# Attention with every head group's q stacked ahead of slot 0, and layer 0's key-side masks as selects after exp

### What does this kernel compute?

```python
q = (x @ Wq.T + bq); k = (x @ Wk.T + bk); v = (x @ Wv.T + bv)          # layer 0, split into heads
scores = einsum('bgkqd,bkld->bgkql', q, k) * SCALE
scores = where(causal, scores, -inf)
out = einsum('bgkql,bkld->bgkqd', softmax(scores), v)
x = x + out
...
q = rope(x @ Wq); k = rope(x @ Wk); v = x @ Wv                          # layer 1, its own half of the rows for q
x = x + attention(q, k, v) @ Wo
```

### What was edited?

Qst and qs have one buffer for each of the four head groups instead of three and two. The first stack is issued by two queues, SyncE and ScalarE, with k ahead of q. TensorE projects v right behind the first q and k, and only then q and k of the next group; groups 2 and 3 are projected in slot -1, and stacked by SyncE around the first maxima rows. In layer 1 the rotation's cosine product moves from GpSimd to VectorE, and k comes before q. In layer 0 the T turns have no mask matmuls: GpSimd sets the wrong side of each diagonal block to 0 in PT behind the exp, and the value product waits for that. The w3 maxima of the NF4 side work move from slot -1 to slot 0, their inverse and the two preparations and normalisations one slot later (slots 1 and 2).

```diff
-            select_p = False
+            select_p = rope is None
...
-                NQB = 3
-                Qst = [sb(ctx, n_(f"Qst{i}"), [P, HH, TQ], F16) for i in range(NQB)]
+                Qst = [sb(ctx, n_(f"Qst{i}"), [P, HH, TQ], F16) for i in range(NG)]
...
-                qs = [sb(ctx, n_(f"qs{i}"), [P, 2, TQ], F16) for i in range(2)]
+                q32, k32 = [sb(ctx, n_(f"q32_{i}"), [P, TQ]) for i in range(2)], sb(ctx, n_("k32"), [P, T])
+                qs = [sb(ctx, n_(f"qs{i}"), [P, 2, TQ], F16) for i in range(NG)]
...
-                uses = [("q", 0), ("k", 0), ("q", 1)] + ([("k", 1)] if NKG > 1 else [])
-                uses += [("v", i) for i in range(NKG)] + [("tm", 0, 0)]
+                first = [("q", 0), ("k", 0)] if NKG > 1 else [("k", 0), ("q", 0)]
+                uses = first + [("v", i) for i in range(NKG)] + [("q", 1)] + ([("k", 1)] if NKG > 1 else [])
+                uses += [("q", 2), ("q", 3), ("tm", 0, 0)]
...
+                def stack(e, g, f):
+
+                    if g == 0:
+                        e.wait_ge(s_init, N_INIT)
+                    if k_new(g):
+                        e.wait_ge(s_kd, g + 1)
+                        for r, k in enumerate(K_TERMS):
+                            to = Kst[g][64 * f + r * HD:64 * f + (r + 1) * HD, :, :]
+                            if NKG > 1:
+                                e.dma_start(to, ks[g][f * 64:(f + 1) * 64, k, :]).then_inc(s_stack[f][g], 16)
+                            else:
+
+                                for a in range(2):
+                                    e.dma_start(to[:, 2 * a:2 * a + 2, :], ks[g][a * 64 + f:(a + 1) * 64:2, k, :]).then_inc(s_stack[f][g], 16)
+                    e.wait_ge(s_qd, g + 1)
+                    for r, k in enumerate(Q_TERMS):
+                        e.dma_start(Qst[g][64 * f + r * HD:64 * f + (r + 1) * HD, :, :],
+                                    qs[g][f * 64:(f + 1) * 64, k, :]).then_inc(s_stack[f][g], 16)
...
-                        stack(0)
-                        stack(1)
+                        stack(sp, 0, 0)
+                        stack(sp, 1, 0)
+                        stack(sp, 1, 1)
                         side.sync(sp, -2)
                         for s in range(-1, NG):
+                            if s < 0:
+                                stack(sp, 2, 0)
+                                stack(sp, 2, 1)
                             if s >= 0:
                                 rows(s, 1)
                             if s + 1 < NG:
                                 rows(s + 1, 0)
-                            if 0 <= s and s + 2 < NG:
-                                stack(s + 2)
+                            if s < 0:
+                                stack(sp, 3, 0)
+                                stack(sp, 3, 1)
                             side.sync(sp, s)
...
+                        def low(g):
+
+                            pool.wait_ge(s_qb, g + 1)
+                            pool.tensor_tensor(qs[g][:, 1, :], q32[g % 2][:, :], qs[g][:, 0, :], ALU.subtract).then_inc(s_qd, 1)
...
-                        if rope is not None:
-                            cosine(0, s_qe, s_qd, s_qrc, q32, qr, cos_q)
-                            cosine(0, s_ke, s_kd, s_krc, k32, kr, cos_k)
-                            cosine(1, s_qe, s_qd, s_qrc, q32, qr, cos_q)
                         side.pool(pool, -2)
+                        low(2)
+                        low(3)
                         side.pool(pool, -1)
                         for s in range(NG):
-                            for hh in range(HH):
-                                for c in range(NCH):
-                                    if select_p:
+                            if select_p:
+                                for hh in range(HH):
+                                    for c in range(NCH):
                                         select(s, hh, c)
-                                    if hh * NCH + c == AT_OUT and s + 2 < NG and rope is not None:
-                                        cosine(s + 2, s_qe, s_qd, s_qrc, q32, qr, cos_q)
-                                    if hh * NCH + c == AT_HIGH and s + 2 < NG:
-                                        low(s + 2, s_qb, s_qd, q32, qs[s % 2])
                             side.pool(pool, s)
...
-                        for g in range(2):
-                            evac_q(g)
-                            if k_new(g):
-                                evac_k(g)
-                            high(g, s_q32, s_qb, q32, qs[g], -1)
-                            if k_new(g):
-                                high(g, s_k32, s_kb, k32, ks[g], -1)
+                        if NKG > 1:
+                            evac_q(0)
+                            evac_k(0)
+                        else:
+                            evac_k(0)
+                            evac_q(0)
+                        high_k(0)
+                        high_q(0)
+                        stack(act, 0, 1)
+                        evac_q(1)
+                        if NKG > 1:
+                            evac_k(1)
+                            high_k(1)
+                        high_q(1)
...
-                                    if n == AT_OUT and 0 <= s and s + 2 < NG:
-                                        evac_q(s + 2)
-                                    if n == AT_HIGH and 0 <= s and s + 2 < NG:
-                                        high(s + 2, s_q32, s_qb, q32, qs[s % 2], s)
+                                    if s == -1 and n in AT_QUERY:
+                                        evac_q(2 + AT_QUERY.index(n))
+                                        high_q(2 + AT_QUERY.index(n))
...
+                        def rotate(g, s_e, s_sw, s_rot, s_out, a, sw, cos_t, sin_t):
+
+                            link = Chain(dve, s_rot, 2 * g)
+                            dve.wait_ge(s_e, g + 1)
+                            link(dve.tensor_tensor(a[:, :], a[:, :], cos_t[:, :], ALU.mult), False)
                             dve.wait_ge(s_sw, 4 * (g + 1))
-                            dve.tensor_tensor(sw[:, :], sw[:, :], sin_t[:, :], ALU.mult).then_inc(s_rs, 1)
-                            dve.wait_ge(s_rc, g + 1)
-                            dve.wait_ge(s_rs, g + 1)
-                            dve.tensor_tensor(a[:, :], r[:, :], sw[:, :], ALU.add).then_inc(s_out, 1)
+                            link(dve.tensor_tensor(sw[:, :], sw[:, :], sin_t[:, :], ALU.mult))
+                            dve.tensor_tensor(a[:, :], a[:, :], sw[:, :], ALU.add).then_inc(s_out, 1)
...
-                        for g in range(2):
-                            if rope is not None:
-                                rotate(g, s_qsw, s_qrc, s_qrs, s_q32, q32, qr, qsw, sin_q)
-                                if k_new(g):
-                                    rotate(g, s_ksw, s_krc, s_krs, s_k32, k32, kr, ksw, sin_k)
-                            low(g, s_qb, s_qd, q32, qs[g])
-                            if k_new(g):
-                                low(g, s_kb, s_kd, k32, ks[g])
+                        rotate_k(0)
+                        rotate_q(0)
+                        low(0, s_kb, s_kd, k32, ks[0])
+                        low(0, s_qb, s_qd, q32[0], qs[0])
+                        for i in range(NKG):
+                            values(i)
+                        rotate_q(1)
+                        if NKG > 1:
+                            low(1, s_kb, s_kd, k32, ks[1])
+                        low(1, s_qb, s_qd, q32[1], qs[1])
...
-                                    if s == -1 and NKG > 1 and n == AT_OUT:
-                                        values(0)
+                                    if s == -1 and n in AT_QUERY:
+                                        rotate_q(2 + AT_QUERY.index(n))
...
-                            if s == -1:
-                                values(NKG - 1)
...
-                                                     Qst[g % NQB][rows, hh, kt * QSTEP:TQ], start=True, stop=select_p)
+                                                     Qst[g ][rows, hh, kt * QSTEP:TQ], start=True, stop=select_p)
                                 if not select_p:
                                     last = masked(to, at, mask_k, (0, QSTEP // 2, QSTEP // 2), (0, QSTEP, 0))
...
-                        def values_fill():
-
-                            v = itertools.chain(*[project_v(i) for i in range(NKG)])
+                        def queries():
+
+                            q = itertools.chain(project(2, 0), project(3, 0))
                             for n in range(SUB):
-                                do(v, (2, 1, 1)[n % 3] if NCH == 3 else 2)
+                                do(q, 3 if NCH == 3 else 4)
                                 if n == AT_BACK:
                                     max_t(0, 0)
                                 yield
@@ -869,7 +861,6 @@
...
```

(91 more changed lines are left out.)

66 lines of the change are left out of this document (25 added, 41 removed).

### What does the profiler show before the change?

One profiled execution on the slowest core, in us unless ns is written; L12 is line 12 of the kernel. 1 busy time (PEld: TensorE's weight loads), 2 busy tenths in 40 slices (PEclk: granted clock), 3 DMA queues, 4 the chain that ended last, 5 costly groups with the idle time before them and its releaser, 6 DMA issues. The chain is left out here.

```text
span 654.2 us, 9576 instructions; the slowest of 8 cores (639.8 to 654.2 us)
## 1 busy us (share of the span) xinstructions
PE 502.4 (77%) x3683; PEld 241.4 (37%) x3683; DVE 458.3 (70%) x729; ACT 266.9 (41%) x648; POOL 174.4 (27%) x147
## 2 busy tenths in 40 slices
PE   2675969789469778887887799997366668759997
PEld 1232424433224333333333344444133334324544
DVE  6159755665499999999999990262359469636656
ACT  4130625454506535653555366121525445712111
POOL 3500011000532244324422442011642547300000
PEclk9977868889769999899989998887666566798999
DMA  8520000000201111011100001000745404200000
GB/s 252 203 96 1 3 26 6 23 3 1 66 0 34 32 34 32 2 33 32 32 2 1 0 1 49 24 25 11 221 134 155 141 14 131 65 1 1 1 17 17
DMA packets 19694, 31.42 MB, mean 48 GB/s; under 512 B 3392, under 2 KB 9152, under 8 KB 19392
## 3 DMA queue, kind: packets, MB, share of 16 engines
q1 hardware_dynamic: 19648, 30.80, 15.1%
HBM read 26.63 MB, written 0.52 MB: 42 GB/s over the span
## 5 line engine op out<-in xcount | busy, mean ns | idle before, releaser
L1087 DVE TENSOR_SCALAR nf_over<-nf_vn 128x1536 f16<-128x1536 f32 x150 | 167.8, 1151 | 0.0
L1097 PE MATMUL score<-nf_over,nf_diag 128*128 128x512 f16 x450 | 116.6, 396 | 29.1 <-DVE nf_over L1087 25.8
L660 DVE TENSOR_REDUCE a_Mx<-score 128x2 f32<-128x256 f32 (+2 forms) x96 | 80.9, 864 | 53.1 <-PE score L791 52.8
L636 ACT ACTIVATE a_PT<-score 128x1024 f32<-128x1024 f32 (+2 forms) x80 | 64.5, 810 | 121.0 <-PE score L791 120.8
L1097 PEld LDWEIGHTS score<-nf_over,nf_diag 128*128 128x128 f16 x450 | 40.5, 101 | 91.7 <-DVE nf_over L1087 45.8
L805 PE MATMUL score<-a_Kst,a_Qst 48*128 48x128 f16 (+2 forms) x192 | 35.2, 373 | 37.8 <-DMA a_Kst<-a_ks 21.0
L1175 POOL TENSOR_TENSOR nf_dq_lo<-nf_dq,nf_dq_hi 128x1024 f16<-128x1024 f32 x11 | 27.4, 2490 | 91.0 <-ACT nf_dq_hi L1368 91.0
L819 PE MATMUL score<-a_Qst,a_Kst 50*128 50x128 f16 (+5 forms) x256 | 35.2, 306 | 19.8 <-DVE a_Mx L660 8.3
L835 PE MATMUL turn<-a_PT,a_V 128*32 128x128 f32 (+5 forms) x512 | 39.8, 425 | 0.7 <-DVE ao L708 0.7
L1363 ACT ACTIVATE nf_dq<-score,nf_am 128x64 f32<-128x64 f32 x176 | 37.2, 362 | 3.2 <-PEq L469 1.9
L1738 PE MATMUL score<-dq_unit,f_xt_hi 128*128 128x512 f16 (+1 forms) x128 | 35.2, 363 | 1.5 <-DVE f_xt_lo L1670 1.5
(11 more groups left out here) (221 smaller groups left out, 1071.9 us busy)
## 6 DMA issues: line engine op xcount, KB each, us to landing
nf_raw<-in_w SPq DMA_DIRECT2D x11, 512.0 KB, 3.7
dq_unit<-in_w SPq DMA_DIRECT2D x5, 1024.0 KB, 10.2
nf_w<-in_w SPq DMA_DIRECT2D x1, 2816.0 KB, 17.3
w_raw<-in_wqkv SPq DMA_DIRECT2D x4, 512.0 KB, 9.0
xres<-in_w SPq DMA_DIRECT2D x2, 1024.0 KB, 6.8
ao<-in_w SPq DMA_DIRECT2D x2, 1024.0 KB, 7.9
a_Qst<-a_qs SPq DMA_DIRECT2D x24, 64.0 KB, 2.6
nf_vn<-in_wqkv SPq DMA_DIRECT2D x4, 384.0 KB, 3.4
```

The costliest lines, as they stand in the source:

```text
L636: act.activation(PT[hh][:, :, chunk_at[c]:chunk_at[c] + chunk_n[c]], score[pair_of["T", s, hh, c]][:, :, 0:chunk_n[c]], ACT.Exp, scale=sca ...
L660: dve.tensor_reduce(Mx[:, u, :, e, qt], score[pair_of["S", g, hh, t]][:, :, s_at[qt]:s_at[qt] + KEYS * (qt + 1)], AX.X, ALU.max).then_inc( ...
L1087: dve.tensor_scalar(over[n % len(over)], unit.vn[i % 2][:, :], NF4_BOUNDS[k], NF4_STEPS[k][0], ALU.is_le if k < NF4.index(0.0) else ALU.is ...
L1097: prod = pe.matmul(self.bank(i, c)[:, :], self.diag[:, at + part, :], over[n % len(over)][:, c * 512:(c + 1) * 512], start=(k == 0 and par ...
```

### What were the times without the change?

| | before |
|---|---|
| median of 3 runs | 653.28 us (648.46 to 653.63) |
| the profiled execution | 656.0 us; span of its slowest core 654.2 us |
| busy in the span | TensorE 502.4 us (77%), VectorE 458.3 (70%), ScalarE 266.9 (41%), GpSimd 174.4 (27%) |
| granted clock of the cores | 0.854 to 0.896 |
| layer 0: first S turn, first exp | 41.1 us, 66.1 us |
| layer 1: first S turn, first exp | 480.3 us, 494.2 us |
| GpSimd select of 128x192 f32 | 0.35 us |

### Did it help?

Run time went down by 3.8%.

The changed kernel takes 626.68 us (median of 3 runs, 626.44 to 627.01) where the kernel before takes 653.28: a ratio of 0.9615 with a 95% interval of 0.9546 to 0.9684. Its profiled execution took 627.0 us, and the span of its slowest core is 625.2 us. One execution of an experiment (the late stacks) fell on a disturbed die and is left out of that kernel's median.

What follows compares the result with a forecast made beforehand. VectorE was taken to set the pace ahead of layer 0's slot 0, and TensorE to be nearly full in slots 0, 1 and 3. Terms -8 +1 -7 -1.5 -2 -5.7 -1 = -24 us gave about 629, stated as 631; range 618 to 644.

Steps and rivals of the forecast that it cites:

- a clock that might fall: Whole kernel: the clock may take some of the gain back, so 631 us was said instead of about 629.
- TensorE is nearly full in slots 0, 1 and 3, so what leaves it is time: Layer 0: TensorE busy 16.82 of 22, 24.24 of 32 and 25.61 of 28 us in slots 0, 1 and 3.
- Slot 1 of layer 0: Layer 0, slot 1: -7 us, with masks and q's projections (about 5 us over slots 0 and 1) off TensorE.
- Slot 0: Layer 0, slot 0: +1 us, as the moved reductions bring VectorE from 14.53 to about 21 of 22 us.
- The masks: Layer 0: mask_k matmuls of 64 blocks leave TensorE, 0.08 us each and twice that at half clock, giving 8 us.
- Slots 2 and 3: Layer 0, slots 2 and 3: -1.5 and -2 us.
- The side work leaving slot -1: Layer 0 before slot 0: work leaves VectorE, maxima of some 11 us stay; despite two queued stacks, first exp 8 us earlier.
- The second queue for the first stack: Layer 1's start: SyncE alone issues 18 stack DMAs while TensorE idles; two queues halve that, -5.7 us.
- Layer 1's slots: Layer 1, slot work: v and q leave it, -1 us.

Runs made afterwards that it cites:

- late stacks: The changed kernel with the stack DMAs of head groups 2 and 3 issued in slots 0 and 1, behind the next slot's maxima rows: 632.98 us, ratio 0.9711.
- queries back: The changed kernel with head groups 2 and 3 projected, evicted, rotated, split and stacked in slots 0 and 1 again: 647.82 us, ratio 0.9932.

### Why was the prediction right in its total and wrong in its terms?

The prediction gave 631 us, with a sum of -24 us and 2 us back for a clock that might fall, and 626.7 was measured, -26.6. The clock did not take any back: the cores had 0.854 to 0.896 before and 0.883 to 0.898 after.

**The main cause.** The kernel is faster because head groups 2 and 3 are projected and stacked ahead of slot 0, out of slots 0 and 1. Two kernels show it from both sides. With masks, side work and one issuing queue as before, so that little but this placement was left of the change, the kernel took 631.6 us, where the kernel before took 653.9 beside it (the interval allows 10 to 22 us). With everything else changed but groups 2 and 3 projected and stacked in slots 0 and 1 it took 647.8 us, 21.1 more than the changed kernel's 626.7. Part of all these distances is clock. With every core granted 0.88 or more the kernel before took 648.0 to 650.2 us, the one with the work put back 641.9, the one with the placement alone 630.9 to 632.0, and the changed one 626.4 to 627.0: the placement gives 16 to 19 of 21 to 24 us, and putting the work back costs 15. Two parts make it up. The wait for a stack just issued is about 6 us, all in layer 1 (633.0 us with the stack DMAs alone put back). The projection is 11 us of the attention stages, 10.4 of them in layer 0. In slot 1 of layer 0, where it is 5.1 us, half is TensorE's own work and half idle time, with waits of 2.5 and 0.9 us for a bank that the projection shares; what the rest waits for was not measured apart.

**"TensorE is nearly full in slots 0, 1 and 3, so what leaves it is time": half right.** Slot 1 of layer 0 was forecast at -7 us and came out at -7.2 (31.1 to 23.9), and that is in part luck. The reason given was 5 us of projections for slots 0 and 1 together and some masks; put back one after the other, the stack's DMAs cost slot 1 2.1 us and the projection 5.1 (and slot 0 2.5). TensorE was not full: it was busy 24 of 32 us there, and the longest wait was for a stack (3.8 us), the next for a bank (1.9 us). Slot 0 was forecast at +1, with VectorE at about 21 us of work, and gave -2.0, with 17.58 in 20.80.

**The masks: wrong.** They were to give 8 us in layer 0. Putting them back on TensorE cost 0.7 us, 627.35 against 626.68, with layer 0's slots no longer at all. TensorE was busy 4.0 us longer in slots 0 to 3, half of the 8 us, and idle that much less: it waits 12.1 us for VectorE's maxima between 60 and 130 us of the changed kernel, and a shorter TensorE waits longer. Slots 2 and 3 were forecast at -1.5 and -2 us on this ground; they grew by 2.2 and 1.6 us. For slot 2 a run shows why: with the NF4 side work in its old slots it takes 16.6 us instead of 20.6. A preparation of 2.5 us of VectorE's time had been moved into it, and the granted clock was 0.83 with it and 1.00 without; how the two share the 4.0 us is open. The sum had side work arriving in slot 0 and left it out of slots 1 and 2.

**The side work leaving slot -1: the mechanism right, the size off, the price missed.** Layer 0's first exp was to come 8 us sooner; it came 5.4 us sooner (66.1 to 60.7), and slot -1 fell from 25.0 to 19.0 us. The sum took 12.8 us off VectorE's 23.6 and so left some 11; it still had 14.39 us of work in the slot. TensorE waits 5.1 us at its end for the maxima rows, which stand behind a stack in SyncE's queue; the forecast had allowed for that, and with the rows first the slot is 2.9 us shorter. And the 6 us were no gain: with the side work put back slot -1 takes 26.9 us, and the kernel 624.4, 2.2 less than the changed one.

**The second queue for the first stack: right in place, partly given back.** Forecast -5.7 us; the first scores of layer 1 come 3.7 us sooner than before and 5.2 sooner than with the same order on one queue (19.9 against 25.1 us). Counted from the start of the layer, the first exp came no sooner (37.5 us before, 38.2 after), as slot -1 of layer 1 grew from 13.9 to 18.3 us: the maxima rows again wait behind a stack. Issuing those rows first moved the wait to the next rows (10.4 us) and left the time at 626.2. On this the Trainium skill, "DMA: Bandwidth & Descriptors", section "Issuing engines are not separate DMA queues", says that starting DMAs from several engines saves only the sequencer's time to initiate them, and calls that usually small beside the DMA. The trace agrees with the first half; here the issue is not small: 18 issues took 3.81 + 7.57 = 11.4 us on one queue, where one such DMA lands 2.6 us after its issue.

**Layer 1's slots: a missed term.** v and q leaving them were to give -1 us in slots 0 to 3, and they fell by 11.0 us (77.1 to 66.1), 7.2 of them in slot 1. The forecast did not look for TensorE's waits of 3.9 to 4.4 us at the start of slots 1 and 2 in either layer, which the chain of waits lists as "issue", with no engine's name: each ends as a stack lands. Moving only the stack DMAs back cost layer 1 6.1 us.

So the right total was luck in part, as errors offset each other: layer 0 was forecast at -17.5 us and gave -11.4, layer 1 at -6.7 and gave -10.3. The remaining 4.9 us of the 26.6 were in no term. 3.4 of them lie behind the attention, where the two cores of the kernel before that never had a clock of 0.81 gained nothing (80.7 and 80.8 us before, 81.7 after); there the gain is that no core of the changed kernel had that clock.

### What carries over to other kernels?

When a stage runs through shared banks, work that needs a turn in them can cost more than its own matmuls (in slot 1 of layer 0 5.1 us, for 2.6 us of TensorE's time; in layer 1 next to nothing): where the buffers allow, try what depends on nothing in the loop ahead of it. A wait with no engine's name at the start of each stage is worth a look at the DMA queue. A queue's order has to be read as one schedule: what is issued ahead of the critical transfer only moves the wait. Before crediting an engine's relief, check that it is not already waiting for another one. And before crediting a change with a whole difference, compare cores and executions of like clock: here 3 to 5 of the 26.6 us were not the change.

### What did the runs show of the hardware?

Long stretches of a clock that is neither full nor half. In the last FFN of the kernel before, core 0 and core 4 do the same work; windows of 584 to 616 us, first core 0, then core 4.

```profile
584.00:616.00 32.00, 32.00 (x144) 15.94 (x143) 17.15 (x55) 4.34 (x8) 0.00 (x0) 0.82 0.00 1
```

```profile
584.00:616.00 32.00, 32.00 (x170) 16.86 (x169) 20.84 (x66) 5.11 (x10) 0.00 (x0) 1.00 0.00 1
```

With 0.82 granted, core 0 gets 144 matmuls done where core 4 gets 170, and its stretch from the last exp to the end takes 88.5 us instead of 80.7. Cores 0 to 3 of the kernel before had it there and in stretches from 455 us on, cores 6 and 7 in the FFN between the layers (398 to 456 us, 0.81) and in layer 1's attention, and cores 4 and 5 not at all, with spans of 641.8 and 639.8 us. In the changed kernel's profile no core had it, and its spans are 617.9 to 625.2. Two cores of the late-stack kernel had it too. The time is the slowest core's, so one such core makes an execution longer: of the 20 executions of the kernel before beside the experiments, 16 had a core under 0.88 and took 652.5 us and more, and the other four 648.0 to 650.2. The changed kernel and the ones with masks, side work or rows' order put back had no core under 0.882 in 15 executions; the one with the queries back had one under 0.87 in 9 of 10. What brings it on was not tried.

VectorE and GpSimd slow each other in the last slot of layer 0. In the kernel after, over all cores, a compare of 128x1536 with nothing on GpSimd beside it takes 0.96 us (56 of them) and a select with nothing on VectorE 0.41 us (101); a select beside compares takes 1.12 us (24). On core 4, while GpSimd normalises, a first compare takes 0.95 us and the next one 2.66, and beside compares three selects take 2.56 us.

```profile
126.73 3.52 DVE L1076 TENSOR_SCALAR a_Qst<-nf_vn 128x1536 f16<-128x1536 f32 x2
...
131.37 0.97 DVE L1076 TENSOR_SCALAR a_Qst<-nf_vn 128x1536 f16<-128x1536 f32 x1
```

```profile
126.74 2.70 POOL L1043 TENSOR_TENSOR nf_vn<-nf_raw,nf_ra 128x1024 f32<-128x1024 f32 x1
...
144.66 2.56 POOL L535 TENSOR_SCALAR_AFFINE_SELECT a_PT<-a_PT 128x256 f32<-128x256 f32 x3 [1.32 <-ACT a_PT L622]
```

The changed kernel puts a normalisation and the selects into the slot in which the compares run, and slot 3 takes 25.3 us instead of 23.7; with the masks back on TensorE it takes 24.3, with the side work back 23.0. That the growth is this mutual slowing is likely, not shown: both runs also take the work itself away.
